# Top-2-of-8 expert gates from one exponential, with their shares on GpSimd, in a four-layer kernel

## The chip, the cores and the metric

The kernel runs on one core of one Trainium2 chip. The metric is the device time of one execution in microseconds (us). The core's engines are TensorE (PE in the rows; PEld is its weight load), VectorE (DVE), ScalarE (ACT), GpSimd (POOL) and SyncE (SP). Each works through its own program in order, and they wait for each other on semaphores.

## The reference, cut to what matters

The input x has shape (8, 32, 16, 16): 2048 tokens of 32 channels. Four layers follow each other, each a spatial mixer and a feed-forward part with a residual and a normalisation ahead of it. The feed-forward parts of layers 0 and 2 are the ones that are changed here, with the same code:

```
router_probs = softmax(x @ router_w + router_b)            # 8 experts a token
top_p, top_i = top_k(router_probs, 2)
top_p = top_p / sum(top_p)
expert_out = einsum("bnd,edc->bnec", x, expert_w) + expert_b
gathered = take_along_axis(expert_out, top_i)               # 2 of 8
return einsum("bnk,bnkc->bnc", top_p, gathered)
```

With l1 and l2 the two largest logits of a token, the two gates are 1/(1+e) and e/(1+e), where e = exp(l2 - l1). On equal logits the lower index wins.

## The kernel before, in words

Tokens lie on the 128 partitions, 16 tokens to each, so logits and gates are 128x128 tiles (16 tokens by 8 experts) and a value for each token is a 128x16 tile. The stage `top2` runs twice, as turn 0 (layer 0, from about 34 us) and turn 1 (layer 2, from about 332 us). Everything is synchronised by hand; the order on an engine is the order of its program.

- TensorE (L1213 to L1259): bias and router (L1215, L1219), the first half of the eight experts' outputs (`experts(0)`, L1230, into banks 2 to 5), the residual (L1114), `experts(1)` into the same banks once ScalarE has copied the first half out, `FILL_GATES` = 4 fill matmuls (L1110, results unused; a fill appears as two instructions), the transpose of the gates `GW` (L1243), the expert biases (L1246), and then four groups `pair` 0 to 3 (L1255, 8 instructions each), which sum the weighted experts in PSUM. Each pair has `FILL_PAIR` = 2 fills ahead of it. Pair p waits for the halved products 2p+1 and 2p+2.
- VectorE (L765 to L803): subtracts each token's maximum (L772, L773), finds the first maximum as a one-hot mask `S1` (L775 to L777; `keys` makes ties unique), masks it out (L778), finds the second in `S2` in the same manner (L779 to L783), adds the masks (L784), multiplies by the exponentials `EX` (L786), sums, inverts and scales (L787 to L789). Most of these are tied by `link`, a semaphore that the engine raises and waits for itself. Then come eight products of expert outputs with gates (L798): four from the copy `EXB` in SBUF (RINGS in the rows) and four from PSUM. The last one is halved on VectorE too (L803): halving adds the columns of four experts to those of the other four.
- GpSimd (L382 to L387): halves products 1 to 7, each as soon as it is there (`weighed`), and raises `halved`.
- ScalarE (L482 to L493): `keep(0)` (L485) copies a bank of expert outputs, then the exponential of the whole 128x128 tile (L489), `keep(1)` to `keep(3)`, and the copy of the turned gates (L493).

Behind the stage stands a normalisation: VectorE's L716 sums the first half after pair 1 and the second half after pair 3, then L721, ScalarE L427, L725, ScalarE L431, L728 and L729, while TensorE runs fills until they are there. The tiles `mean`, `var`, `sd` and `s16` (128x16) are work space that normalisations share.

Of the kernel before, what the change touches and what calls it, by code (L numbers as in the profile page):

```python
# [46 lines left out]
FILL_LAST = 1  # L47
FILL_TAIL, FILL_HATS = 12, 2
FILL_KEYS = 3
FILL_GATES, FILL_PAIR = 4, 2  # L50
FILL, FILL_EC = (13, 18, 12, 6, 5, 9, 12, 8), 2
FILL_HOP, FILL_PROB, FILL_DRAIN = 2, 8, 3
GROUPS3 = 8
# [70 lines left out]
def metaformer(nc, x_in, cst_in, wa_in, wb_in, wc_in, wd_in, out):  # L124
# [3 lines left out]
    with ExitStack() as ctx:  # L128
# [93 lines left out]
        def cv(name, n, c=0, p0=0, np_=P):  # L222
            return cst[p0:p0 + np_, CST[name] + c:CST[name] + c + n]
# [22 lines left out]
            sem(n) for n in ("att_ready", "att_turned", "attc_ready", "u_done"))  # L246
        routed, gate_ready, ex_ready, expert_done, expert_kept, weighed = (
            sem(n) for n in ("routed", "gate_ready", "ex_ready", "expert_done", "expert_kept", "weighed"))
        halved, last_halved, mixed_done = sem("halved"), sem("last_halved"), sem("mixed_done")
        pa_set, h_turned, ht_ready = sem("pa_set"), sem("h_turned"), sem("ht_ready")  # L250
        gw_ready, gw_turned, gwt_ready = (sem(n) for n in ("gw_ready", "gw_turned", "gwt_ready"))
# [81 lines left out]
        def _(pool):  # L333
# [47 lines left out]

            def top2(turn):  # L382

                for s in range(NT // 2 - 1):
                    pool.wait_ge(weighed, turn * 8 + s + 1)
                    first, last = (view(PR, s * 512 + o, [[256, 2], [1, 128]]) for o in (0, 128))
                    pool.tensor_tensor(first, first, last, ALU.add).then_inc(halved, 1)  # L387
# [27 lines left out]
        def _(act):  # L415
# [66 lines left out]
            def top2(turn):  # L482
                def keep(s):
                    act.wait_ge(expert_done, turn * 8 + s + 1)
                    act.activation(view(EXB, s * 512, [[1, 512]]), bank[2 + s][:, :], ACT.Copy).then_inc(expert_kept, 1)  # L485

                keep(0)
                act.wait_ge(gate_ready, turn + 1)
                act.activation(EX[:, :], LG[:, :], ACT.Exp).then_inc(ex_ready, 1)  # L489
                for s in range(1, B4):  # L490
                    keep(s)
                act.wait_ge(gw_turned, turn + 1)
                act.activation(GT[:, 0:P], bank[1][:, 0:P], ACT.Copy).then_inc(gwt_ready, 1)  # L493
# [197 lines left out]
        def _(dve):  # L691
            links = [0]

            def link(ins):

                links[0] += 1
                ins.then_inc(dve_chain, 1)
                dve.wait_ge(dve_chain, links[0])
# [66 lines left out]
            def top2(turn):  # L765

                by_e = lambda t: view(t, 0, [[E8, NT], [1, E8]])
                one = lambda t: view(t, 0, [[1, NT], [0, E8]])
                keys = view(cst, CST["keys"], [[0, NT], [1, E8]])
                dve.wait_ge(routed, turn + 1)  # L770
                routes = view(bank[1], 0, [[E8, NT], [1, E8]])
                link(dve.tensor_reduce(s16[:, :], routes, AX.X, ALU.max))  # L772
                dve.tensor_tensor(by_e(LG), routes, one(s16), ALU.subtract).then_inc(gate_ready, 1)  # L773
                dve.wait_ge(gate_ready, turn + 1)
                link(dve.scalar_tensor_tensor(by_e(KEY), by_e(LG), 0.0, keys, ALU.is_ge, ALU.mult))  # L775
                link(dve.tensor_reduce(s16[:, :], by_e(KEY), AX.X, ALU.max))
                link(dve.tensor_tensor(by_e(S1), by_e(KEY), one(s16), ALU.is_equal))  # L777
                link(dve.scalar_tensor_tensor(by_e(KEY), by_e(S1), -BIG, by_e(LG), ALU.mult, ALU.add))  # L778
                link(dve.tensor_reduce(s16[:, :], by_e(KEY), AX.X, ALU.max))  # L779
                link(dve.tensor_tensor(by_e(S2), by_e(KEY), one(s16), ALU.is_equal))  # L780
                link(dve.tensor_tensor(by_e(KEY), by_e(S2), keys, ALU.mult))
                link(dve.tensor_reduce(s16[:, :], by_e(KEY), AX.X, ALU.max))
                link(dve.tensor_tensor(by_e(S2), by_e(KEY), one(s16), ALU.is_equal))  # L783
                link(dve.tensor_tensor(by_e(S1), by_e(S1), by_e(S2), ALU.add))  # L784
                dve.wait_ge(ex_ready, turn + 1)
                link(dve.tensor_tensor(by_e(GW), by_e(S1), by_e(EX), ALU.mult))  # L786
                link(dve.tensor_reduce(s16[:, :], by_e(GW), AX.X, ALU.add))  # L787
                link(dve.reciprocal(mean[:, :], s16[:, :]))
                dve.tensor_tensor(by_e(GW), by_e(GW), one(mean), ALU.mult).then_inc(gw_ready, 1)  # L789
                dve.wait_ge(gw_ready, turn + 1)  # L790
                for s in range(NT // 2):
                    if s < B4:
                        dve.wait_ge(expert_kept, turn * B4 + s + 1)
                        outputs = view(EXB, s * 512, [[256, 2], [C, E8], [1, C]])
                    else:
                        dve.wait_ge(expert_done, turn * 8 + s + 1)
                        outputs = view(bank[2 + s - B4], 0, [[256, 2], [C, E8], [1, C]])
                    dve.tensor_tensor(view(PR, s * 512, [[256, 2], [C, E8], [1, C]]), outputs,  # L798
                                      view(GW, (s // 4 * 8 + s % 4) * E8, [[4 * E8, 2], [1, E8], [0, C]]),
                                      ALU.mult).then_inc(weighed, 1)  # L800
                dve.wait_ge(weighed, turn * 8 + 8)
                first, last = (view(PR, 7 * 512 + o, [[256, 2], [1, 128]]) for o in (0, 128))
                dve.tensor_tensor(first, first, last, ALU.add).then_inc(last_halved, 1)  # L803

            def expert_choice(turn, w, at):
                dve.wait_ge(ec_logits, turn + 1)
# [294 lines left out]
        def _(pe):  # L1101
# [10 lines left out]
            def residual(bk, col, x0, n):  # L1112

                pe.matmul(bk[:, col:col + n], ident, XT[:, x0:x0 + n], start=True, stop=False, skip_group_check=True)  # L1114
# [98 lines left out]
            def top2(turn, w, at, nx):  # L1213
# [23 lines left out]
                    pe.wait_ge(xt_kept, 5)  # L1237
                for bh in range(NBH):
                    residual(moe_out[bh][0], 0, bh * NPIX, NPIX)
                experts(1)  # L1240
                keep_warm(bank[0], FILL_GATES)
                pe.wait_ge(gw_ready, turn + 1)
                pe.transpose(bank[1][:, 0:P], GW[:, :], ident).then_inc(gw_turned, 1)  # L1243
                pe.wait_ge(gwt_ready, turn + 1)
# [1 line left out]
                    pe.matmul(moe_out[bh][0][:, 0:NPIX], GT[:, 0:P], w_(w, at["eb"] + bh * NPIX, NPIX), start=False, stop=False,  # L1246
                              skip_group_check=True)
                for pair in range(4):
                    keep_warm(bank[0], FILL_PAIR)
                    bh, at_col = pair // 2, pair % 2 * 2 * C  # L1250
                    pe.wait_ge(halved, turn * 7 + min(2 * pair + 2, 7))
                    if pair == 3:
                        pe.wait_ge(last_halved, turn + 1)
                    for e in range(E8 // 2):
                        ins = pe.matmul(view(moe_out[bh][0], at_col, [[P, 2], [C, 2], [1, C]]), ident,  # L1255
                                        view(PR, pair * 1024 + e * C, [[256, 2], [512, 2], [1, C]]), start=False,
                                        stop=(e == E8 // 2 - 1), skip_group_check=True)
                    if pair % 2:
                        ins.then_inc(mixed_done, 1)  # L1259
# [541 lines left out]
```

## Time and profile before

| | |
|---|---|
| median of 3 runs | 425.0 us (424.41 to 425.51) |
| profiled execution | 425.13 us |
| its span, first to last instruction | 423.3 us |
| mean granted TensorE clock | 0.988 of full speed |
| busy in the span | TensorE 90%, VectorE 79%, ScalarE 68%, GpSimd 39% |

The span leaves out what lies around the first and last instruction, 1.83 us here. A busy share is that of the whole span, and TensorE's holds its fills. In a row of the timeline the first number is the start, the second the time from there to the end of the group.

### The profile page before, as it was taken

The numbers are of one execution on the slowest core, as the hardware profiler recorded it, in microseconds if no ns is written. First come the engines' busy times: TensorE is split into PE (matmuls) and PEld (weight loads), VectorE is DVE, ScalarE is ACT, GpSimd is POOL, SyncE is SP. The second block draws the span as 40 slices with busy tenths as digits, with TensorE's granted clock in tenths as the row PEclk, the third lists the DMA queues.
The fourth block names the chain that finished last, engine by engine and source line by source line (L and its number), as shares of the span: only waits on it lengthen the run. The fifth ranks groups of instructions, "written<-read, shape, count | busy, mean of one in ns | idle before, by whom it ended". The sixth has DMA issues, their size and how long they took to land.

```text
span 423.3 us, 9885 instructions
## 1 busy us (share of the span) xinstructions
PE 381.8 (90%) x4014; PEld 260.3 (61%) x4014; DVE 332.9 (79%) x660; ACT 289.6 (68%) x514; POOL 166.1 (39%) x138
## 2 busy tenths in 40 slices
PE   6789999989899998989999988899999899898897
PEld 5576943223237756666677666667679686555575
DVE  3869697999973486999998678899996775999441
ACT  4845296998936568997751688988712537899471
POOL 5002300000000068789996477999992050000000
PEclk9988999999999999999999999999999899999999
DMA  7300040000015000000000000000000000000000
GB/s 295 137 2 0 2 96 2 2 0 2 2 32 241 2 2 2 2 2 3 2 2 0 2 2 4 1 2 2 2 2 2 0 2 1 2 2 2 2 2 26
DMA packets 1629, 9.29 MB, mean 22 GB/s; under 512 B 208, under 2 KB 976, under 8 KB 1104
## 3 DMA queue, kind: packets, MB, share of 16 engines
q1 hardware_dynamic: 1440, 8.59, 5.7%
q8 instruction: 32, 0.52, 0.5%
q14 instruction: 13, 0.11, 0.1%
q10 hardware_dynamic: 144, 0.07, 0.1%
HBM read 7.40 MB, written 0.26 MB: 18 GB/s over the span
## 4 chain that ended last, share of the span: by engine, by line
PE 33%; DVE 29%; ACT 18%; POOL 11%; issue 7%; DMA 1%; DVEq 0%; SPq 0%; ACTq 0%; POOLq 0%
PE bank L1379 6%; DVE wb L962 4%; ACT RINGS L662 4%; POOL wb L371 4%; PE bank L1110 4%; ACT RINGS L590 3%; PE bank L1457 3%; PE bank L1602 2%; DVE RINGS L868 2%; ACT RINGS L593 2%; DVE PRD L962 2%; DVE RINGS L859 2%; PE bank L1582 2%; POOL RINGS L387 2%; POOL PRD L371 2%
## 5 line engine op out<-in xcount | busy, mean ns | idle before, releaser
L1457 PE MATMUL bank<-VB,RINGS 64*128 64x144 f32 x1152 | 93.3, 298 | 5.7 <-DVE VB L953 1.8
L1457 PEld LDWEIGHTS bank<-VB,RINGS 64*128 64x128 f32 x1152 | 75.5, 186 | 27.7 <-issue 10.7
L1110 PE MATMUL bank<-cst 128*128 128x128 f32 x442 | 62.6, 285 | 0.0
L1110 PEld LDWEIGHTS bank<-cst 128*128 128x128 f32 x442 | 55.8, 195 | 5.8 <-issue 3.4
L354 POOL TENSOR_TENSOR HY<-OM,cst 128x324 f32<-128x324 f32 x16 | 11.6, 749 | 116.3 <-DVE LXA L915 112.5
L962 DVE TENSOR_TENSOR PRD<-bank,HY 128x864 f32<-128x864 f32 x48 | 50.1, 1050 | 6.4 <-PE bank L1457 6.4
L590 ACT ACTIVATE RINGS<-bank,cst 128x768 f32<-128x768 f32 x48 | 42.5, 886 | 17.0 <-PE bank L1440 17.0
L962 DVE TENSOR_TENSOR wb<-bank,HY 128x864 f32<-128x864 f32 x48 | 50.4, 1050 | 4.4 <-PE bank L1457 4.3
L593 ACT ACTIVATE RINGS<-RINGS,cst 128x768 f32<-128x768 f32 x48 | 44.9, 936 | 1.6
L531 ACT ACTIVATE RINGS<-PRD,wb 128x2048 f32<-128x2048 f32 (+1 forms) x21 | 39.5, 1919 | 4.5 <-PE bank L1379 3.5
L1379 PE MATMUL bank<-RINGS,cst 128*32 128x512 f32 x336 | 39.7, 594 | 2.4 <-DVE RINGS L868 2.0
L1440 PE MATMUL bank<-RINGS,cst 32*128 32x256 f32 x288 | 34.0, 424 | 6.3 <-ACT RINGS L590 6.1
L371 POOL TENSOR_TENSOR wb<-wb 128x864 f32<-128x864 f32 x16 | 32.5, 2037 | 7.6 <-DVE wb L962 7.6
L371 POOL TENSOR_TENSOR PRD<-PRD 128x864 f32<-128x864 f32 x16 | 32.5, 2032 | 1.6 <-DVE PRD L962 1.6
L387 POOL TENSOR_TENSOR RINGS<-RINGS 128x256 f32<-128x256 f32 x14 | 12.5, 926 | 51.8 <-DVE RINGS L798 51.8
L662 ACT ACTIVATE RINGS<-RINGS,nm 128x256 f32<-128x256 f32 x64 | 31.5, 497 | 1.3 <-DVE nm L1065 1.3
L1379 PEld LDWEIGHTS bank<-RINGS,cst 128*32 128x32 f32 x336 | 10.3, 110 | 28.6 <-issue 18.2
L427 ACT ACTIVATE SQ<-XN 128x256 f32<-128x256 f32 x16 | 6.0, 417 | 31.3 <-DVE XN L721 31.3
L1602 PE MATMUL bank<-cst,RINGS 128*128 128x128 f32 x128 | 20.8, 286 | 4.9 <-ACT RINGS L662 4.4
L1065 DVE CUSTOM_DVE_ANT_0 RINGS<-bank,wd 128x256 f32<-128x256 f32 x64 | 22.7, 421 | 2.8 <-PE bank L1582 2.8
L380 POOL TENSOR_TENSOR PRD<-PRD 128x432 f32<-128x432 f32 (+1 forms) x16 | 24.8, 1574 | 0.0
L363 POOL TENSOR_TENSOR HY<-HY,OM 128x324 f32<-128x324 f32 x32 | 23.7, 763 | 1.0 <-ACT HY L582 0.9
(277 smaller groups left out, 704.9 us busy)
## 6 DMA issues: line engine op xcount, KB each, us to landing
wd<-in_wd SPq DMA_DIRECT2D x1, 2793.0 KB, 10.6
wb<-in_wb SPq DMA_DIRECT2D x1, 2112.0 KB, 10.2
wc<-in_wc SPq DMA_DIRECT2D x1, 1027.0 KB, 12.2
cst<-in_cst SPq DMA_DIRECT2D x1, 766.0 KB, 5.6
PRD<-PRD SPq DMA_DIRECT2D x1, 324.0 KB, 3.5
PRD<-PRD SPq DMA_DIRECT2D x1, 323.9 KB, 4.7
PRD<-PRD SPq DMA_DIRECT2D x1, 323.8 KB, 5.5
XC<-in_x SPq DMA_DIRECT2D x2, 128.0 KB, 2.5
```

What stands on the lines that cost most here:

```text
L371: pool.tensor_tensor(second, second, first, ALU.add).then_inc(paired, 1)
L380: pool.tensor_tensor(second, second, third, ALU.add).then_inc(paired, 1)
L531: return act.activation(out, x, ACT.Abs, scale=-1.0, bias=view(wb, WB["lw"] + 9 * g + tap, [[1, 1]]))
L590: act.activation(view(HX, hx, [[NPIX, 3], [1, NPIX]]), view(bank[4], 0, [[512, 3], [1, NPIX]]), ACT.Abs, bias=cv("mx", 1)).then_inc(abs_do ...
L593: act.activation(view(HX, hx, [[1, 3 * NPIX]]), view(HX, hx, [[1, 3 * NPIX]]), ACT.Relu, scale=-1.0, bias=cv("one", 1)).then_inc(hat_ready, 1)
L662: ins = act.activation(view(SM3, at, [[1, 256]]), view(SM3, at, [[1, 256]]), ACT.Exp, scale=-1.0, bias=nm[:, u:u + 1], accum_out=rs[:, u:u ...
L962: dve.tensor_tensor(view(prd(i, half), t * TRIO, [[3 * COLS, GP], [6 * NR, CG], [1, 6 * NR]]), view(bank[q % 2 * 2], 0, [[512, GP], [6 * N ...
L1110: pe.matmul(bk[:, 0:P], ident, ident, start=True, stop=True)
L1379: ins = pe.matmul(bank[2][32 * j:32 * j + 32, :], cv(rep, 32, 28 - 4 * g), two_images(slot, j), start=(n == 0), stop=(n == len(PE_JOBS) - ...
L1440: pe.matmul(bank[4 + quad][:, 0:NPIX], cv("select", P, t * P, 32 * quad, 32), view(LXT, i % 2 * NPIX, [[1, NPIX]], 32 * quad, 32), start=T ...
L1457: ins = pe.matmul(view(bank[q % 2 * 2 + gp], k3 * NR, [[3 * NR, 2 * CG], [1, NR]]), view(HX, b % 2 * HXN + (3 * t + k3) * NPIX + half * P, ...
L1602: ins = pe.transpose(turned3_bank[s % 3][:, (2 * kt + j) * P:(2 * kt + j + 1) * P], view(SM3, s % 6 * 512 + (2 * j + kt) * P, [[1, P]]), i ...
```

## The change

VectorE's reduction for the second maximum writes `var` and raises `second_ready`. ScalarE takes the exponential of that 128x16 tile alone (e, since the first maximum was subtracted), waits for it, and adds one. VectorE inverts that into `mean` between two steps of its search for the second mask. GpSimd makes the two shares: `sd` = e/(1+e), and `S1` times 1/(1+e) in place. VectorE ends with `S2` times `sd` plus `S1`. GpSimd halves products 1 to 6 and VectorE 7 and 8. On TensorE three fills stand ahead of `experts(1)` where four stood behind it, and pairs 0 and 3 lose their two fills each.

```diff
-FILL_GATES, FILL_PAIR = 4, 2
+FILL_GATES, FILL_PAIR, ON_POOL = 3, (0, 2, 2, 0), 6
@@ gpsimd, top2
-                for s in range(NT // 2 - 1):
+                by_e = view(S1, 0, [[E8, NT], [1, E8]])
+                pool.wait_ge(ratio_ready, turn + 1)
+                pool.tensor_tensor(sd[:, :], EX[:, 0:NT], mean[:, :], ALU.mult).then_inc(shares_ready, 1)
+                pool.tensor_tensor(by_e, by_e, view(mean, 0, [[1, NT], [0, E8]]), ALU.mult).then_inc(shares_ready, 1)
+                for s in range(ON_POOL):
@@ scalar, top2
                 keep(0)
-                act.wait_ge(gate_ready, turn + 1)
-                act.activation(EX[:, :], LG[:, :], ACT.Exp).then_inc(ex_ready, 1)
+                act.wait_ge(second_ready, turn + 1)
+                act.activation(EX[:, 0:NT], var[:, :], ACT.Exp).then_inc(ex_ready, 1)
+                act.wait_ge(ex_ready, 2 * turn + 1)
+                act.activation(EX[:, NT:2 * NT], EX[:, 0:NT], ACT.Identity, bias=cv("one", 1)).then_inc(ex_ready, 1)
@@ vector, top2
+                dve.tensor_reduce(var[:, :], by_e(KEY), AX.X, ALU.max).then_inc(second_ready, 1)
+                dve.wait_ge(second_ready, turn + 1)
+                link(dve.tensor_tensor(by_e(S2), by_e(KEY), one(var), ALU.is_equal))
+                link(dve.tensor_tensor(by_e(KEY), by_e(S2), keys, ALU.mult))
+                dve.wait_ge(ex_ready, 2 * turn + 2)
+                dve.reciprocal(mean[:, :], EX[:, NT:2 * NT]).then_inc(ratio_ready, 1)
                 link(dve.tensor_reduce(s16[:, :], by_e(KEY), AX.X, ALU.max))
                 link(dve.tensor_tensor(by_e(S2), by_e(KEY), one(s16), ALU.is_equal))
-                link(dve.tensor_tensor(by_e(KEY), by_e(S2), keys, ALU.mult))
-                link(dve.tensor_reduce(s16[:, :], by_e(KEY), AX.X, ALU.max))
-                link(dve.tensor_tensor(by_e(S2), by_e(KEY), one(s16), ALU.is_equal))
-                link(dve.tensor_tensor(by_e(S1), by_e(S1), by_e(S2), ALU.add))
-                dve.wait_ge(ex_ready, turn + 1)
-                link(dve.tensor_tensor(by_e(GW), by_e(S1), by_e(EX), ALU.mult))
-                link(dve.tensor_reduce(s16[:, :], by_e(GW), AX.X, ALU.add))
-                link(dve.reciprocal(mean[:, :], s16[:, :]))
-                dve.tensor_tensor(by_e(GW), by_e(GW), one(mean), ALU.mult).then_inc(gw_ready, 1)
+                dve.wait_ge(shares_ready, 2 * turn + 1)
+                link(dve.tensor_tensor(by_e(GW), by_e(S2), one(sd), ALU.mult))
+                dve.wait_ge(shares_ready, 2 * turn + 2)
+                dve.tensor_tensor(by_e(GW), by_e(GW), by_e(S1), ALU.add).then_inc(gw_ready, 1)
@@
-                dve.wait_ge(weighed, turn * 8 + 8)
-                first, last = (view(PR, 7 * 512 + o, [[256, 2], [1, 128]]) for o in (0, 128))
-                dve.tensor_tensor(first, first, last, ALU.add).then_inc(last_halved, 1)
+                for s in range(ON_POOL, NT // 2):
+                    dve.wait_ge(weighed, turn * 8 + s + 1)
+                    first, last = (view(PR, s * 512 + o, [[256, 2], [1, 128]]) for o in (0, 128))
+                    dve.tensor_tensor(first, first, last, ALU.add).then_inc(last_halved, 1)
@@ tensor, top2
+                keep_warm(bank[0], FILL_GATES)
                 experts(1)
-                keep_warm(bank[0], FILL_GATES)
@@
                 for pair in range(4):
-                    keep_warm(bank[0], FILL_PAIR)
+                    keep_warm(bank[0], FILL_PAIR[pair])
                     bh, at_col = pair // 2, pair % 2 * 2 * C
-                    pe.wait_ge(halved, turn * 7 + min(2 * pair + 2, 7))
                     if pair == 3:
-                        pe.wait_ge(last_halved, turn + 1)
+                        pe.wait_ge(last_halved, 2 * (turn + 1))
+                    else:
+                        pe.wait_ge(halved, turn * ON_POOL + 2 * pair + 2)
```

## Rows read from the trace of the kernel before

**Rows 1.** The page's first part: the span, and busy time of each engine.
```profile
span 423.3 us, 9885 instructions
PE 381.8 (90%) x4014; PEld 260.3 (61%) x4014; DVE 332.9 (79%) x660; ACT 289.6 (68%) x514; POOL 166.1 (39%) x138
```

**Rows 2.** Chain that ended last, turn 0: start, duration, engine, tile, line, count.
```profile
40.15 4.00 POOL RINGS L387 x4
...
44.20 1.16 PE bank L1255 x8
...
45.80 0.92 PE bank L1255 x8
46.72 0.45 PE bank L1110 x4
47.17 0.91 PE bank L1255 x8
```

**Rows 3.** Timeline of VectorE, turn 0; in brackets idle time and who ended it.
```profile
34.15 0.29 DVE L772 TENSOR_REDUCE s<-bank 128x16 f32<-128x128 f32 x1
...
36.11 0.29 DVE L779 TENSOR_REDUCE s<-KEY 128x16 f32<-128x128 f32 x1
...
37.73 0.29 DVE L784 TENSOR_TENSOR S<-S 128x128 f32<-128x128 f32 x1
...
38.99 0.29 DVE L789 TENSOR_TENSOR GW<-GW,mean 128x128 f32<-128x128 f32 x1
39.31 3.56 DVE L798 TENSOR_TENSOR RINGS<-RINGS,GW 128x512 f32<-128x512 f32 x4
...
45.30 0.49 DVE L803 TENSOR_TENSOR RINGS<-RINGS 128x256 f32<-128x256 f32 x1
```

**Rows 4.** Timeline of GpSimd, turn 0.
```profile
40.15 6.22 POOL L387 TENSOR_TENSOR RINGS<-RINGS 128x256 f32<-128x256 f32 x7 [34.22 <-DVE RINGS L798]
```

**Rows 5.** Timeline of VectorE and ScalarE, turn 1.
```profile
334.69 0.29 DVE L782 TENSOR_REDUCE s<-KEY 128x16 f32<-128x128 f32 x1
...
333.69 0.60 ACT L485 ACTIVATE RINGS<-bank 128x512 f32<-128x512 f32 x1 [1.65 <-PE bank L1230]
334.19 0.30 ACT L489 ACTIVATE EX<-LG 128x128 f32<-128x128 f32 x1
```

**Rows 6.** Groups by line and shape, ScalarE: busy us, mean ns of one, idle before.
```profile
L478 ACT ACTIVATE e<-den 128x16 f32<-128x16 f32 x1 | 0.2, 203 | 0.0
```

**Rows 7.** Groups by line, GpSimd, same columns.
```profile
L371 POOL TENSOR_TENSOR wb<-wb 128x864 f32<-128x864 f32 x16 | 32.5, 2037 | 7.6 <-DVE wb L962 7.6
L354 POOL TENSOR_TENSOR HY<-OM,cst 128x324 f32<-128x324 f32 x16 | 11.6, 749 | 116.3 <-DVE LXA L915 112.5 <-DVE LXA L948 3.9
L1795 POOL MEMSET const-float32-0.0<- 128x1 f32 x1 | 0.1, 106 | 0.2 <-issue 0.2
```

**Rows 8.** Single lines' instructions: shortest, median, longest ns; first and last start.
```profile
L387 POOL TENSOR_TENSOR RINGS<-RINGS x14: 722/900/1173, 40.2 to 343.1; 128x256 f32<-128x256 f32 x14
...
L798 DVE TENSOR_TENSOR RINGS<-RINGS,GW x8: 684/951/1214, 39.3 to 339.3; 128x512 f32<-128x512 f32 x8
```

**Rows 9.** Timeline of TensorE, turn 0.
```profile
37.73 1.50 PE L1230 MATMUL bank<-wb,XNC 32*128 32x256 f32 x16
39.16 1.16 PE L1110 MATMUL bank<-cst 128*128 128x128 f32 x8
40.15 0.27 PE L1243 MATMUL bank<-cst,GW 128*128 128x128 f32 x1
40.79 1.13 PE L1246 MATMUL bank<-wb,GT 128*128 128x256 f32 x4 [0.37 <-ACT GT L493]
```

**Rows 10.** Stretches of 1 us: busy PE, PEld, DVE, ACT, POOL; clock; DMA.
```profile
36.00:37.00 1.00, 1.00 (x3) 0.82 (x4) 0.90 (x4) 1.00 (x4) 0.00 (x0) 0.50 0.00 0
...
40.00:41.00 1.00, 0.63 (x5) 0.40 (x5) 1.00 (x3) 0.52 (x2) 0.85 (x1) 1.00 0.00 0
45.00:46.00 1.00, 1.00 (x12) 1.00 (x10) 0.97 (x3) 0.00 (x0) 1.00 (x2) 1.00 0.00 0
```

More of the change, by code:

```diff
@@ L248, in metaformer @@
             sem(n) for n in ("routed", "gate_ready", "ex_ready", "expert_done", "expert_kept", "weighed"))
+        second_ready, ratio_ready, shares_ready = sem("second_ready"), sem("ratio_ready"), sem("shares_ready")
         halved, last_halved, mixed_done = sem("halved"), sem("last_halved"), sem("mixed_done")
```

## The prediction

> **What bounds the kernel now.** I read the page's first part, then the chain of waits over the stage `top2`, then each engine's timeline there, and last the rows that price the new instructions. The first part says only that no engine fills the span: TensorE 90% with its fills, VectorE 79% [rows 1]. So the stage's own chain has to be read. In turn 0 VectorE runs alone from L772 at 34.15 to the end of L789, and the first product starts at 39.31 [rows 3]. That is 5.16 us for 16 small instructions, most of them 0.29 long and 0.32 to 0.33 apart: L779 at 36.11 and L784 at 37.73 are five steps apart, 0.324 each [rows 3]. Behind the first product GpSimd takes over: four halvings in 4.00 us, from 40.15 to 44.15 [rows 2]. Behind the fourth TensorE takes over without a gap: pair 1 at 44.20, two fills (0.45; the same two stand at 45.35), pair 2 at 45.80 (0.92), two fills again, pair 3 at 47.17 (0.91), up to 48.08 [rows 2]. These three stretches are on the path that sets the end; turn 1 has the same chain (its products start 5.16 after its L772, too), so each term below counts twice.
>
> **VectorE's search: 16 instructions become 14.** Gone are the addition of the masks, the multiplication by `EX`, the sum over experts and the last scaling; added are `S2` times `sd` and the final addition. The reciprocal moves ahead of L782. Two steps of 0.325 fewer are 0.65, if none of the new waits is felt. Measured from L772 as zero: the second maximum ends at 2.25, the two mask steps stand at 2.28 and 2.60, the reciprocal at 2.93.
>
> The first new wait is for ScalarE. A 128x16 exponential took 203 ns [rows 6]; I take the same for the addition of one. Each hop costs 0.03, the gap between two linked VectorE steps. In turn 0 the exponential starts at 36.43, both are done by 36.89, and the reciprocal wants them at 37.08: 0.19 to spare. In turn 1 ScalarE is late: `keep(0)` starts at 333.69 and the next instruction only at 334.19 [rows 5]. From there 0.20, 0.03, 0.20 and 0.03 give 334.65, and the reciprocal would start where L782 stood, 334.69 [rows 5]. It just fits, so I charge nothing; if each ScalarE instruction took the 0.30 of L489 [rows 5], turn 1 would lose 0.16. `keep(1)` to `keep(3)` move back by up to 0.5, but `experts(1)`, which waits for them, moves back by 0.74 too (below).
>
> The second new wait is for GpSimd, which otherwise stood idle for 34.22 us here [rows 4]. No row shows these two shapes there. From below: 324 columns took 749 ns and 864 took 2037, so 2.39 ns a column, and 128 columns would be 0.28; a one-column memset took 0.11 [rows 7]. From above: the shortest 256-column addition, 0.72, for each [rows 8]. I take 0.15 and 0.35, nearest to half of the 256-column row, as the larger widths show cost that goes with the width. GpSimd starts a hop of 0.15 after its releaser (first product 39.31 plus 0.684, halving at 40.15 [rows 3, 4, 8]). The reciprocal ends at 3.18, so the shares are there at 3.48 and 3.83. VectorE wants the first at 3.86 and the second at 4.18, after L782 and L783 have run: 0.35 to spare. Products would start at 4.51 instead of 5.16.
>
> What this leaves out is that both engines then use SBUF. Where they did so before, both lost: products took a median of 951 ns against 684 at the shortest, halvings 900 and up to 1173 against 722 [rows 8]. The second share (3.48 to 3.83) lies over the second mask (3.53). If the mask waits it out, the chain loses 0.30 and the gain is 0.35; if neither is held up, it is 0.65. I take the middle, 0.50, since I can't say which starts first.
>
> This is also a rule of the Trainium skill, and one that speaks against this change: the page "SBUF — State Buffer", section "SBUF: two separate sides", calls the port pair shared by VectorE and GpSimd "an exclusive lock", taken for a whole instruction by a VectorE instruction with two SBUF inputs against a GpSimd one that reads SBUF. The contended rows above lose about what such alternation would take. By the rule the gain is the 0.35 and the kernel ends near 423.4; without it 0.65 and 422.8.
>
> **TensorE ahead of the pairs.** Three fills now stand before `experts(1)`. Eight fill instructions stood from 39.16 until the transpose at 40.15, 0.99, so six take 0.74, and `experts(1)` moves from 37.73 to 38.47; the eight behind it are gone [rows 9]. The transpose comes 0.25 earlier, at 39.90, and gates are ready at 38.8: the transpose never waits. The biases end at 41.67 instead of 41.92 [rows 9]. Pair 0 needs halvings 1 and 2, due near 40.15 + 2.00 - 0.50 = 41.65. It starts at 41.7 without its two fills, ends at 42.7, pair 1's fills end at 43.2, and pair 1 waits for halving 4 at 43.65. So the path still runs through GpSimd, with 0.45 to spare on TensorE; the fills moved and those dropped ahead of pair 0 are worth nothing by themselves. If that cover went, their price would be what exceeds 0.45.
>
> **From halving 4 to the end.** With everything 0.50 earlier pair 1 starts at 43.70, pair 2 at 43.70 + 1.15 + 0.45 = 45.30. It needs halving 6: the last three of seven took 2.22 of the 6.22 [rows 2, 4], 0.74 each, so halving 6 stood at 45.63 and comes at 45.13. Pair 2 ends at 46.22 and pair 3 follows at once, its fills gone, if the two halvings on VectorE are done. The products end near 45.30 - 0.50 = 44.80 [rows 3], and two halvings at 0.49 end at 45.78, or 45.5 when they overlap like other neighbours; even held up once by GpSimd's sixth (0.27, as above) they are at 46.05, 0.17 before they are needed. So the moved halving costs nothing, the lost seventh halving of GpSimd gives nothing, and the two fills give 0.45. VectorE's first sum behind pair 1 starts up to 0.1 later than its old 45.7, but the second, which sets the end, still waits for pair 3. Pair 3 ends at 46.22 + 0.91 = 47.13 instead of 48.08.
>
> **The sum.** 0.50 + 0.45 = 0.95 a turn, 1.9 for both. Behind the stage everything waits for pair 3 and moves with it; fills that follow start at pair 3's end, too. No wait in either stage is for a transfer from memory. The profiled execution took 425.13, so it becomes 423.2; it stands 0.13 above the median 425.0, so I predict 423.1.
>
> **Rivals.**
> - *The shares come late.* GpSimd's start on a new instruction shape, or its hop, may cost far more than the width says. With 0.72 for each, the second is there at 4.77, the search gains 0.06, and only the fills' 0.45 stays: 0.5 a turn, 424.0. For: no row has an instruction this small with two inputs. Against: cost goes with the width between 324 and 864 columns [rows 7].
> - *The end of the stage moves to another engine.* If VectorE's two halvings, pair 2's wait for halving 6, or TensorE's later `experts(1)` end last, the dropped fills give nothing: 0.5 a turn, 424.0. For: spares are only 0.17 to 0.45. Against: each was worked out with its bound.
> - *The other side: TensorE's clock.* It stood at half (1.2 of 2.4 GHz) over the middle of both stages, as at 36 to 37 us [rows 10], although TensorE was busy then; in the stretch before it, it had idled. The change takes five fills from each turn, and around the pairs TensorE now waits where it filled. Should the clock fall in the pairs as it did there, the 3.4 us from pair 1 to pair 3 are bound by TensorE and would take up to 3.4 longer; even half of that, 1.7, beats the 0.95: +0.75 a turn, 426.5. It decides once more than 0.95 us of work is lost to the half clock from pair 1 on. Against: at 40 to 41 us TensorE was busy for only 0.63 and the clock stayed full, as it did through the pairs [rows 10].
> - *Both engines' use of SBUF, either way.* If the second mask waits for the share in both turns, the gain is 0.35 + 0.45 = 0.80 a turn, 423.4 (0.25 of the chance, since the contended rows [rows 8] lean that way); if it is never held up, 1.1 a turn, 422.8 (0.15).
>
> **How the numbers follow.** The forecast with its own spread (gain 1.5 to 2.2, the last rival's 0.25 and 0.15 in it) gets 0.64; late shares 0.13, another end of the stage 0.13, the clock 0.10. What a measurement can tell from no change is 0.3%, 1.3 us, so the middle two count as within 0.3% but for a part near the border: faster 0.67, same 0.23, slower 0.10. The range takes in the top gain less 0.6 for the spread of runs (before: 424.41 to 425.51), 422.2, and both middle rivals with that spread, 424.9; the clock lies outside.
>
> **What would show it.** Right: products start 4.5 to 4.8 us after L772's counterpart; the reciprocal follows its predecessor without idle time in both turns; GpSimd's shares take 0.1 to 0.2 and 0.3 to 0.5 us; the chain goes from halving 4 through pairs 1, 2 and 3 with a single pair of fills between 1 and 2 and none before 3. Wrong: idle time of VectorE before the final addition (shares), of TensorE before pair 3 (halvings on VectorE) or pair 2 (GpSimd's sixth), or a clock below full from pair 1 on.

## The result: 0.42% faster, and the profile after

The changed kernel has a median of 423.74 us over 12 runs, beside 425.16 for the kernel before on the same chip; the ratio is 0.9958 (0.9945 to 0.9972), which is 1.8 us. Timed again later, beside other kernels, it gave 0.9958 (0.9944 to 0.9971) and a median of 423.14. The forecast was 1.9 us and 423.1. One of the 12 runs of the change took 519.74 us at a mean clock of 0.653; runs over 1.5% above a kernel's fastest, this one and three of gates_only below, are left out of the ratios but not of the medians. The profiled execution has a span of 422.2 us, 1.1 less than before [rows 1].

The timeline of the changed kernel, turn 0, VectorE (DVE), then GpSimd (POOL), then ScalarE (ACT): start, time to the end of the group, engine, line.

```profile
33.88 0.29 DVE L779 TENSOR_REDUCE s<-bank 128x16 f32<-128x128 f32 x1
...
35.84 0.29 DVE L786 TENSOR_REDUCE var<-KEY 128x16 f32<-128x128 f32 x1
...
36.48 0.29 DVE L789 TENSOR_TENSOR KEY<-S,cst 128x128 f32<-128x128 f32 x1
36.92 0.25 DVE L791 RECIPROCAL mean<-EX 128x16 f32<-128x16 f32 x1
37.09 0.23 DVE L792 TENSOR_REDUCE s<-KEY 128x16 f32<-128x128 f32 x1
37.35 0.34 DVE L793 TENSOR_TENSOR S<-KEY,s 128x128 f32<-128x128 f32 x1
37.73 0.38 DVE L795 TENSOR_TENSOR GW<-S,sd 128x128 f32<-128x128 f32 x1
38.14 0.29 DVE L797 TENSOR_TENSOR GW<-GW,S 128x128 f32<-128x128 f32 x1
38.47 3.55 DVE L806 TENSOR_TENSOR RINGS<-RINGS,GW 128x512 f32<-128x512 f32 x4
...
37.33 0.22 POOL L387 TENSOR_TENSOR sd<-EX,mean 128x16 f32<-128x16 f32 x1 [31.39 <-DVE mean L791]
37.51 0.45 POOL L388 TENSOR_TENSOR S<-S,mean 128x128 f32<-128x128 f32 x1
39.24 5.42 POOL L392 TENSOR_TENSOR RINGS<-RINGS 128x256 f32<-128x256 f32 x6 [1.28 <-DVE RINGS L806]
...
36.27 0.21 ACT L494 ACTIVATE EX<-var 128x16 f32<-128x16 f32 x1
36.51 0.31 ACT L496 ACTIVATE EX<-EX,cst 128x16 f32<-128x16 f32 x1
```

The same kernel in turn 1, VectorE, then its sum behind pair 3 in turn 0 and in turn 1:

```profile
330.50 0.29 DVE L779 TENSOR_REDUCE s<-bank 128x16 f32<-128x128 f32 x1 [2.02 <-PE bank L1228]
...
334.92 3.56 DVE L806 TENSOR_TENSOR RINGS<-RINGS,GW 128x512 f32<-128x512 f32 x4
...
46.81 0.42 DVE L723 TENSOR_REDUCE s<-bank 128x8 f32<-128x256 f32 x1 [1.19 <-PE bank L1265]
...
343.26 0.42 DVE L723 TENSOR_REDUCE s<-bank 128x8 f32<-128x256 f32 x1 [1.19 <-PE bank L1265]
```

The first product starts 38.47 - 33.88 = 4.59 us after the stage's start, against 5.16 [rows 3]; in turn 1 it is 334.92 - 330.50 = 4.42. The reciprocal (L791) starts 0.44 after L789 rather than 0.33: ScalarE's addition took 0.31. The next reduction starts 0.17 behind it, less than a linked step, since nothing waits for the reciprocal there. The second mask takes 0.34 and the multiplication 0.38 instead of 0.29: these two stand beside the 128x128 share on GpSimd (37.51 to 37.96). The final addition finds its share there.

The chain that ended last in the changed kernel, same stage: start, duration, engine, tile, line, count.

```profile
39.24 4.06 POOL RINGS L392 x4
...
43.34 1.16 PE bank L1265 x8
44.50 0.45 PE bank L1119 x4
44.95 1.83 PE bank L1265 x16
```

Two later stretches of 4 us of the same execution: busy PE, PEld, DVE, ACT, POOL, then the clock, then the share and rate of DMA.

```profile
359.26:363.26 4.00, 3.15 (x24) 2.04 (x24) 2.93 (x11) 3.42 (x14) 0.00 (x0) 0.77 0.00 0
363.26:367.26 4.00, 3.67 (x34) 2.23 (x31) 3.83 (x18) 2.80 (x10) 0.00 (x0) 0.80 0.01 2
```

Halving 4 ends 4.83 us after the first product's start, as before (4.84 [rows 2, 3]), and pairs 2 and 3 are one group of 16 with no fills between. From here on a stage is measured from the first reduction of `top2` to VectorE's sum behind pair 3. It was 13.95 us in both turns before (in turn 0 from 34.15 [rows 3] to 48.10, the line below of VectorE's timeline); it is 46.81 - 33.88 = 12.93 and 343.26 - 330.50 = 12.76 now, 2.21 less together.

```profile
48.10 0.42 DVE L716 TENSOR_REDUCE s<-bank 128x8 f32<-128x256 f32 x1 [1.97 <-PE bank L1255]
```

The span shrank by only 1.1. Turn 0 begins 0.27 earlier, the stretch between the turns is the same to 0.03, and the stretch behind turn 1 is 1.35 longer: there TensorE's clock fell to half in this execution (means 0.77 and 0.80 above), in attention code that the change doesn't touch, where the profile before has 1.00 throughout. A run's time moves with such falls. Of eighteen runs of the kernel before whose mean clock was 1.000, sixteen took 424.10 to 424.42 and the other two 424.79 and 424.95; the one such run of the change took 422.23. So the gain is read from the ratio over many runs and from the stages, not from two spans.

### The profile page after: what moved, and what is told of

It is laid out like the page before. It is cut to its first block, busy times and chain, and to the rows that moved or that the text cites. A ratio compares the mean times of both kernels' runs of the same rounds, so it can differ in the third digit from the quotient of the medians.

```text
span 422.2 us, 9849 instructions
## 1 busy us (share of the span) xinstructions
PE 380.1 (90%) x3994; PEld 258.7 (61%) x3994; DVE 332.5 (79%) x658; ACT 290.2 (69%) x516; POOL 165.6 (39%) x140
## 4 chain that ended last, share of the span: by engine, by line
PE 34%; DVE 28%; ACT 18%; POOL 11%; issue 7%; DMA 1%; DVEq 0%; SPq 0%; ACTq 0%
PE bank L1389 6%; DVE wb L971 4%; ACT RINGS L669 4%; POOL wb L372 4%; PE bank L1119 3%; PE bank L1467 3%; ACT RINGS L597 3%; PE bank L1612 2%; PE bank L1592 2%; DVE RINGS L877 2%; DVE PRD L971 2%; DVE RINGS L868 2%; ACT RINGS L600 2%; POOL RINGS L392 2%; POOL PRD L372 2%
## 5 line engine op out<-in xcount | busy, mean ns | idle before, releaser
L1119 PE MATMUL bank<-cst 128*128 128x128 f32 x422 | 59.5, 284 | 0.0
L1119 PEld LDWEIGHTS bank<-cst 128*128 128x128 f32 x422 | 53.4, 195 | 5.3 <-issue 2.8
L1450 PEld LDWEIGHTS bank<-RINGS,cst 32*128 32x128 f32 x288 | 15.1, 182 | 13.2 <-issue 8.6
```

The source lines that it names most:

```text
L1119: pe.matmul(bk[:, 0:P], ident, ident, start=True, stop=True)
L1450: pe.matmul(bank[4 + quad][:, 0:NPIX], cv("select", P, t * P, 32 * quad, 32), view(LXT, i % 2 * NPIX, [[1, NPIX]], 32 * quad, 32), start=T ...
```

## The experiments

Each ratio is against the kernel before, run beside it on the same chip, with its 95% interval; the rows come from several chips. "Stage" is as above, turn 0 and turn 1 of one profiled execution.

| kernel | first product after | stage | median us | ratio |
|---|---|---|---|---|
| before | 5.16, 5.16 | 13.95, 13.95 | 424.9 to 425.4 | 1 |
| the change | 4.59, 4.42 | 12.93, 12.76 | 423.74 | 0.9958 (0.9945 to 0.9972) |
| the change again | 4.48, 4.42 | 12.81, 13.30 | 423.14 | 0.9958 (0.9944 to 0.9971) |
| fills_only | 5.15, 5.16 | 14.54, 13.49 | 424.35 | 1.0005 (0.9984 to 1.0026) |
| gates_only | 4.47, 4.42 | 16.55, 14.95 | 428.61 | 1.0044 (1.0010 to 1.0077) |
| gates_fills_ahead | 4.47, 4.42 | 13.26, 14.10 | 424.38 | 0.9974 (0.9959 to 0.9990) |
| gates_keeps_first | 5.13, 5.08 | 13.93, 13.87 | 425.63 | 1.0011 (0.9988 to 1.0034) |
| seven_on_pool | 4.48, 4.57 | 13.38, 12.91 | 424.19 (one run) | |
| shares_on_dve | 4.62, 4.77 | 13.36, 13.12 | 423.67 | 0.9959 (0.9942 to 0.9976) |
| no_pair_fills | 4.47, 4.57 | 12.80, 12.91 | 423.17 | 0.9962 (0.9948 to 0.9976) |
| pair0_whole | 4.48, 4.43 | 11.75, 11.72 | 420.99 | 0.9927 (0.9902 to 0.9953) |
| pair0_shares_dve | 4.62, 4.78 | 13.35, 12.91 | 421.62 | 0.9925 (0.9898 to 0.9951) |
| pair0_keep1 | 4.48, 5.06 | 12.90, 12.93 | 422.67 | 0.9934 (0.9907 to 0.9960) |

The runs whose mean clock was 1.000 show the kernels without falls of the clock: 423.70, 423.74 and 423.80 for fills_only, 424.57 to 425.39 (four) for gates_keeps_first, 423.15 and 423.23 for gates_fills_ahead, 422.23 for the change, 422.12 and 422.16 for shares_on_dve, beside 424.10 to 424.42 for nearly all of the kernel before.

**The fills alone.**

```diff
-FILL_GATES, FILL_PAIR = 4, 2
+FILL_GATES, FILL_PAIR = 3, (0, 2, 2, 0)
...
+                keep_warm(bank[0], FILL_GATES)
                 experts(1)
-                keep_warm(bank[0], FILL_GATES)
```

> The kernel before with the change's fills alone (three ahead of experts(1), none ahead of pairs 0 and 3); gates, shares and halvings as before. The stage is measured from the start of VectorE's first reduction of top2 to the start of its sum behind pair 3: 13.95 us in both turns before, 12.93 and 12.76 with the whole change. Theory (only the fills ahead of pair 3 were on the path): 13.5 in both turns, 0.9 us off the kernel, ratio near 0.998. Rival (the fills hid a wait, for GpSimd's seventh halving or VectorE's last): 13.95, ratio 1.000. Rival (fewer fills lower the clock): a granted clock below 1.0 from pair 1 on and a stage above 14.5.

Turn 1 came as the theory said, 13.49. Turn 0 took 14.54, and the kernel gained nothing that can be measured. Stretches of 1 us of fills_only, turn 0 (busy PE first, the clock third from the end):

```profile
38.55:39.55 1.00, 0.41 (x3) 0.01 (x1) 0.90 (x4) 0.00 (x0) 0.00 (x0) 1.00 0.00 0
39.55:40.55 1.00, 0.46 (x2) 0.27 (x3) 0.97 (x3) 0.44 (x2) 0.00 (x1) 1.00 0.00 0
...
41.55:42.55 1.00, 0.00 (x1) 0.00 (x0) 1.00 (x2) 0.32 (x2) 1.00 (x2) 1.00 0.00 0
42.55:43.55 1.00, 0.79 (x3) 0.79 (x4) 1.00 (x2) 0.00 (x0) 1.00 (x2) 0.55 0.00 0
43.55:44.55 1.00, 1.00 (x7) 1.00 (x6) 1.00 (x3) 0.00 (x0) 1.00 (x3) 0.50 0.00 0
```

The gates still come at 5.15, so with no fills behind `experts(1)` TensorE stands idle for them and then for halving 2 (busy 0.41, 0.46 and 0.00), and the clock falls to half just as the pairs begin. Its three runs without such a fall were 0.3 to 0.7 below the kernel before, where the theory had 0.9. This is the rival of the prediction on the other side, in a kernel with the change's fills but not its gates.

**The gates alone.**

```diff
-FILL_GATES, FILL_PAIR, ON_POOL = 3, (0, 2, 2, 0), 6
+FILL_GATES, FILL_PAIR, ON_POOL = 4, (2, 2, 2, 2), 7
...
-                keep_warm(bank[0], FILL_GATES)
                 experts(1)
+                keep_warm(bank[0], FILL_GATES)
...
-                        pe.wait_ge(last_halved, 2 * (turn + 1))
+                        pe.wait_ge(halved, turn * ON_POOL + 7)
+                        pe.wait_ge(last_halved, turn + 1)
```

> The changed kernel with the old fills (four behind experts(1), two ahead of each pair) and seven halvings on GpSimd: the new search for gates alone. Theory (the gain of the search passes through the halvings to the end unchanged): the first product starts 4.59 and 4.42 us after the stage's start as with the whole change, against 5.16 before, and the stage takes 13.4 and 13.2; 1.3 us off the kernel, ratio near 0.997. Rival (the transpose and the biases on TensorE are then last, since the four fills stand before the transpose): pair 1 starts no earlier than 10.05 behind the stage's start and the stage stays at 13.95.

The first product came 0.7 earlier and the kernel got slower. The rival named the right engine, not the size. Timeline of gates_only, turn 0, TensorE and then ScalarE:

```profile
35.45 0.69 PE L1239 MATMUL bank<-wb,XNC 32*128 32x256 f32 x2
36.85 2.15 PE L1239 MATMUL bank<-wb,XNC 32*128 32x256 f32 x14 [0.71 <-ACT RINGS L490]
38.93 2.08 PE L1119 MATMUL bank<-cst 128*128 128x128 f32 x8
...
41.59 2.07 PE L1255 MATMUL bank<-wb,GT 128*128 128x256 f32 x4 [0.37 <-ACT GT L500]
...
34.47 0.60 ACT L490 ACTIVATE RINGS<-bank 128x512 f32<-128x512 f32 x1 [0.58 <-PE bank L1239]
35.76 0.22 ACT L494 ACTIVATE EX<-var 128x16 f32<-128x16 f32 x1 [0.69 <-DVE var L786]
...
36.22 1.55 ACT L490 ACTIVATE RINGS<-bank 128x512 f32<-128x512 f32 x3
```

Stretches of 1 us of gates_only, turn 0, same columns as above:

```profile
35.49:36.49 1.00, 0.65 (x3) 0.25 (x2) 0.89 (x4) 0.70 (x3) 0.00 (x0) 1.00 0.00 0
36.49:37.49 1.00, 0.64 (x3) 0.45 (x4) 0.93 (x4) 1.00 (x3) 0.63 (x2) 1.00 0.00 0
...
38.49:39.49 1.00, 1.00 (x8) 0.62 (x4) 1.00 (x3) 0.00 (x0) 0.76 (x1) 0.64 0.00 0
39.49:40.49 1.00, 1.00 (x7) 1.00 (x6) 1.00 (x2) 0.00 (x0) 1.00 (x2) 0.50 0.00 0
...
44.49:45.49 1.00, 1.00 (x7) 1.00 (x6) 0.00 (x0) 0.00 (x0) 0.53 (x1) 0.50 0.00 0
```

Here the clock is full at the stage's start, unlike in the profile before [rows 10], so TensorE and ScalarE are early. ScalarE then waits 0.69 for the second maximum, with the copies of banks 1 to 3 queued behind that wait. `experts(1)` waits for those copies: TensorE idles 0.71 in the middle of it, seen as busy 0.65 and 0.64 in two stretches, and its clock falls to half from 38.7. The eight fill instructions behind `experts(1)` then take 2.08 instead of 1.16, the biases 2.07 instead of 1.13 [rows 9], and pairs start late. The path runs through TensorE. GpSimd and VectorE, where the gain is, are done by 45.1. Not every run goes like this: four of the twelve took 424.35 to 424.73, the other eight 427.39 to 431.25, and the profile is of one of the eight.

Two experiments take this apart. The first only puts three fills ahead of `experts(1)`:

```diff
-FILL_GATES, FILL_PAIR, ON_POOL = 4, (2, 2, 2, 2), 7
+FILL_GATES, FILL_PAIR, ON_POOL = 3, (2, 2, 2, 2), 7
...
+                keep_warm(bank[0], FILL_GATES)
                 experts(1)
-                keep_warm(bank[0], FILL_GATES)
```

> gates_only with three fills ahead of experts(1) instead of four behind it; two fills ahead of each pair and seven halvings on GpSimd as before. gates_only had a median of 428.6 us and stages of 16.55 and 14.95: TensorE stood idle ahead of experts(1) (0.71 us, behind ScalarE's copies, which the exponential's wait had pushed back) and its clock fell to half from 5 us into the stage. Theory (the fills ahead of experts(1) cover that wait and keep the clock up): stages of 13.2 to 13.4, median 423.9, ratio 0.997. Rival (gates_only was slow for another reason, the place of the fills has no part in it): median 428, ratio 1.004.

The ratio is 0.9974, as the theory had it (0.997); the two intervals don't overlap. Its turn 0 takes 13.26; in turn 1 (14.10) the clock fell to half from 336.4 in spite of the fills, so they make a fall rarer or later, they don't exclude it. The second leaves the fills and moves ScalarE's copies ahead of its wait:

```diff
                 keep(0)
+                for s in range(1, B4):
+                    keep(s)
                 act.wait_ge(second_ready, turn + 1)
                 ...
-                for s in range(1, B4):
-                    keep(s)
```

> gates_only with ScalarE copying all four banks (keep(0) to keep(3)) before it waits for the second maximum. Theory (the copies queued behind ScalarE's new wait are what makes TensorE idle): no idle time of TensorE ahead of experts(1) and a full clock through the pairs, while the reciprocal comes up to 0.9 us later: first product 5.2 to 5.4 us after the stage's start, stages of 14.0 to 14.2, median 425.3, ratio 1.001. Rival (another cause): the same half clock from 5 us into the stage and a median of 428 or more.

The ratio (1.0011) came as the theory said, the first product (5.13 and 5.08) and the stages (13.93 and 13.87) about a tenth of a microsecond below what it gave, and the profiled clock stayed full. With the copies ahead of the wait TensorE no longer idles ahead of `experts(1)`: the queue behind ScalarE's new wait is thus what makes it idle. The fall of the clock after it is what the rows show in each such execution; that the idle time causes the fall is supported by both edits that remove it, in one profile each.

**The moved halving and the remaining fills.** The change with seven halvings on GpSimd:

```diff
-FILL_GATES, FILL_PAIR, ON_POOL = 3, (0, 2, 2, 0), 6
+FILL_GATES, FILL_PAIR, ON_POOL = 3, (0, 2, 2, 0), 7
...
-                        pe.wait_ge(last_halved, 2 * (turn + 1))
+                        pe.wait_ge(halved, turn * ON_POOL + 7)
+                        pe.wait_ge(last_halved, turn + 1)
```

> The changed kernel with seven halvings on GpSimd and one on VectorE, as before; gates and fills as changed. Theory (the moved halving is worth nothing): stages of 12.9 and 12.8 us as with the whole change. Rival (without the two fills the seventh halving on GpSimd would end last): pair 3 waits for GpSimd, stages longer by 0.1 to 0.5.

Its turn 1 has 12.91. In turn 0 (13.38) the clock fell over the biases. In both, pairs 2 and 3 are one gapless group of 16, so pair 3 didn't wait for the seventh halving. TensorE was late for other reasons in both turns, so the change's own times decide: there pair 3 starts at about 44.95 + 0.91 = 45.86, 7.39 behind the first product, and a seventh halving on GpSimd would be done before that: in turn 0 here it ended 7.06 behind the first product (39.56 + 6.29 - 38.79). Moving it is worth nothing. And the change without fills ahead of any pair:

```diff
-FILL_GATES, FILL_PAIR, ON_POOL = 3, (0, 2, 2, 0), 6
+FILL_GATES, FILL_PAIR, ON_POOL = 3, (0, 0, 0, 0), 6
```

> The changed kernel without any fills ahead of the pairs. Pair 2 then waits for GpSimd's halving 6, which came 0.29 before pair 2 started. Theory (the two fills ahead of pair 2 are on the path for what halving 6 leaves): stages 0.24 shorter, 12.7 and 12.5, the kernel 0.5 us faster than the change, ratio 0.995. Rival (with fewer fills TensorE idles for halvings and its clock falls more often): a ratio above 0.997 and a spread of runs as that of the fills alone (423.7 to 428.1).

Stages of 12.80 and 12.91 and a ratio of 0.9962: neither the half microsecond nor the loss came. The chain of no_pair_fills, turn 0:

```profile
39.24 5.43 POOL RINGS L392 x6
...
44.72 2.07 PE bank L1265 x16
```

It goes from halving 6 straight to pairs 2 and 3, 0.23 earlier than their 44.95 in the change. But these 16 instructions now take 2.07 instead of 1.83: a group that TensorE has waited for takes 1.16, one that follows others 0.91, as pairs 1 and 3 show at the full clock [rows 2]. The wait for halving 6 costs what the dropped fills save.

**The shares on VectorE.**

```diff
-                pool.tensor_tensor(sd[:, :], EX[:, 0:NT], mean[:, :], ALU.mult).then_inc(shares_ready, 1)
-                pool.tensor_tensor(by_e, by_e, view(mean, 0, [[1, NT], [0, E8]]), ALU.mult).then_inc(shares_ready, 1)
...
+                dve.wait_ge(ratio_ready, turn + 1)
+                dve.tensor_tensor(sd[:, :], EX[:, 0:NT], mean[:, :], ALU.mult).then_inc(shares_ready, 1)
+                dve.tensor_tensor(by_e(S1), by_e(S1), one(mean), ALU.mult).then_inc(shares_ready, 1)
                 link(dve.tensor_tensor(by_e(S2), by_e(KEY), one(s16), ALU.is_equal))
```

> The changed kernel with both shares computed on VectorE instead of GpSimd. Theory (GpSimd's shares are hidden but for 0.14 us of contention): two more VectorE steps, 0.20 + 0.33, less 0.14: first product at 4.9 us instead of 4.5, stages longer by 0.35 to 0.4, median 0.7 us above the whole change's 423.7. Rival (TensorE's experts(1), transpose and biases end last ahead of the pairs, gates have time to spare): stages unchanged and a median of 423.7.

The ratio is 0.9959, as the rival had it; the theory's 0.7 us would be 0.9975, which lies at the edge of the interval. Closer are the runs at a mean clock of 1.000: 422.12 and 422.16, where the change took 422.23. So the rival holds for the time, on few runs; the stages (13.36 and 13.12) did grow, with TensorE at half clock for part of both. Timeline of shares_on_dve, VectorE, turn 0:

```profile
37.36 0.23 DVE L788 TENSOR_REDUCE s<-KEY 128x16 f32<-128x128 f32 x1
37.62 0.17 DVE L790 TENSOR_TENSOR sd<-EX,mean 128x16 f32<-128x16 f32 x1
37.71 0.28 DVE L791 TENSOR_TENSOR S<-S,mean 128x128 f32<-128x128 f32 x1
37.91 0.28 DVE L792 TENSOR_TENSOR S<-KEY,s 128x128 f32<-128x128 f32 x1
38.23 0.29 DVE L794 TENSOR_TENSOR GW<-S,sd 128x128 f32<-128x128 f32 x1
```

Two pieces of its chain that ended last, turn 0:

```profile
37.62 2.10 PE bank L1238 x14
...
40.35 2.08 PE bank L1254 x4
```

The two added instructions, on which nothing waits at once, cost 0.09 and 0.20 from start to start, not 0.53, and the mask and the multiplication are back at 0.28 and 0.29 as GpSimd no longer works beside them. The first product comes 0.14 later than in the change's later profile (4.48) in turn 0 and 0.35 in turn 1, where 0.16 of it is the reciprocal's wait for ScalarE. In this execution that isn't on the path: ahead of the pairs the path ran through `experts(1)`, transpose and biases on TensorE, the biases at half clock (2.08 instead of 1.13).

**Where the stage is bound now, and a faster version.** If GpSimd's four halvings hold up pair 1 while TensorE waits, then TensorE can sum all eight experts of pair 0 itself:

```diff
-FILL_GATES, FILL_PAIR, ON_POOL = 3, (0, 2, 2, 0), 6
+FILL_GATES, FILL_PAIR, ON_POOL = 3, (0, 0, 0, 0), 6
...
-                for s in range(ON_POOL):
+                for s in range(2, ON_POOL):
...
+                    elif pair:
+                        pe.wait_ge(halved, turn * (ON_POOL - 2) + 2 * pair)
                     else:
-                        pe.wait_ge(halved, turn * ON_POOL + 2 * pair + 2)
-                    for e in range(E8 // 2):
+                        pe.wait_ge(weighed, turn * 8 + 2)
+                    n = E8 if pair == 0 else E8 // 2
+                    for e in range(n):
```

> The changed kernel, but pair 0 sums all eight experts on TensorE (16 instructions instead of 8) straight from the products, so GpSimd halves only products 3 to 6, and no pair has fills. Theory (halving 4 on GpSimd is what ends last ahead of pair 1, and TensorE idles meanwhile): the path runs through TensorE from the biases on, 1.84 + 3 x 0.92 us of pairs from 7.3 behind the stage's start: a stage of 11.9 and 11.8, 1.0 a turn less than the whole change, 2.0 for the kernel, ratio to before near 0.990. Rival (halving 4 is not on the path, the pairs are bound elsewhere): stages of 12.9 and 12.8 and a ratio of 0.996. Rival (without fills the clock falls): clock below 1.0 in the pairs, stages above 13.

The stages are 11.75 and 11.72, about 1.1 shorter than with the change, as the theory said. The ratio is 0.9927, where it had 0.990: six of the ten runs took 420.18 to 421.27, the other four 422.62 to 424.93, and no profile shows one of those four. It is faster than the kernel before; its interval just overlaps with that of the change. Timeline of pair0_whole, turn 0, VectorE and GpSimd:

```profile
38.36 2.50 DVE L806 TENSOR_TENSOR RINGS<-RINGS,GW 128x512 f32<-128x512 f32 x4
...
40.33 3.16 POOL L392 TENSOR_TENSOR RINGS<-RINGS 128x256 f32<-128x256 f32 x4 [2.48 <-DVE RINGS L806]
```

Its chain that ended last, turn 0:

```profile
39.98 1.13 PE bank L1255 x4
41.11 4.50 PE bank L1268 x40
```

The 40 pair instructions run without a gap behind the biases. The four products from SBUF take 2.50 instead of 3.55, since GpSimd begins behind the third instead of the first. Two variants of it. The first has the edit of shares_on_dve as well, and nothing else:

> pair0_whole with both shares on VectorE. pair0_whole had stages of 11.7 and a median of 420.99 and its path ran through ScalarE's copies, experts(1), transpose, biases and 40 pair instructions on TensorE. Theory (the gates have time to spare there): the first product starts 0.15 to 0.35 later and the stages stay at 11.7, ratio 0.993 as pair0_whole. Rival (the shares on GpSimd pay): stages of 11.9 to 12.1, ratio 0.994 or more.

The ratio agrees with the theory (0.9925). The profiled stages don't: 13.35 and 12.91, with 2.07 for the biases and 5.17 for the 40 pair instructions in turn 0, against 1.13 and 4.50 above. The clock stood at a mean of 0.57 from 40 to 44 us there. So this profile says nothing of the shares, and the ratio can't tell 0.2 us a turn. Its two fastest runs, 420.31 and 420.37, lie 0.1 to 0.2 above the two fastest of pair0_whole (420.18 and 420.19); which theory holds for this kernel stays open.

The second moves one copy ahead of ScalarE's wait:

```diff
                 keep(0)
+                keep(1)
                 act.wait_ge(second_ready, turn + 1)
                 ...
-                for s in range(1, B4):
+                for s in range(2, B4):
```

> pair0_whole with keep(1) moved ahead of ScalarE's wait for the second maximum, where ScalarE stood idle for 0.69 us. Theory (ahead of the pairs the path runs through the copies to experts(1)): experts(1) starts 0.5 us earlier, stages of 11.3 to 11.5 where the clock is full from the start, median near 420.2, ratio 0.990. Rival (where the clock is half at the start, keep(0) ends late and keep(1) pushes the exponential back by 0.5): stages of 12.0, median 421.5.

Here `experts(1)` ended 0.5 earlier in turn 0, yet biases and pairs met the half clock there (12.90). In turn 1 the clock was at half at the start, and the rival's mechanism came: the reciprocal waited 0.67 for ScalarE and the first product stood at 5.06, though the stage (12.93) was again bound by TensorE. At 0.9934 it is no better than pair0_whole.

**The change once more.**

> The changed kernel as it is, beside the others of this call. Its stages were 12.93 and 12.76 us, its first profile had TensorE's clock at half over both stages' first half. Expected: ratio 0.996 as before. If this profile has the full clock at the stage's start, the path ahead of the pairs should run through ScalarE's copies and experts(1) on TensorE, not through VectorE's search, as it did with the shares on VectorE; the theory that GpSimd's shares pay says that it runs through the search in either case.

The ratio repeats. Both turns began with the full clock, and the expectation was half wrong: turn 0 (12.81) ran through the search and GpSimd, turn 1 (13.30) through TensorE, where the clock fell over the biases. Its chain, turn 1:

```profile
336.40 2.08 PE bank L1255 x4
338.47 1.53 PE bank L1265 x8
```

A stretch of the same execution, the clock third from the end:

```profile
336.50:337.50 1.00, 1.00 (x3) 0.82 (x4) 1.00 (x2) 1.00 (x1) 1.00 (x2) 0.50 0.00 0
```

In the profiles of the change the two paths end about half a microsecond apart (12.76 and 13.30 in turn 1), and TensorE's clock decides between them.

## Why the prediction came out as it did, point by point

- **The total, 1.9 forecast: 1.8 by the ratio, and in part by luck.** The two stages together shrank by 2.21 in the first profile and by 1.79 in the later one. The search gave 0.31 more than forecast, and falls of the clock elsewhere, which the sum left at nothing, took time back (1.35 in the first profile). At a mean clock of 1.000 the change is 1.9 to 2.2 below the kernel before, in one run.
- **The chain from search through four halvings to the pairs: right.** The pieces have the predicted order, and halving 4 came 4.83 behind the first product.
- **VectorE's search, 0.50 forecast: 0.57 and 0.74.** The bound of 0.65 was too low for turn 1. The reciprocal was priced as a full step, but the reduction behind it doesn't wait for it and starts after 0.17, which gives back about 0.15 (0.33 for a linked step). In turn 0 ScalarE's addition took 0.31, not the 0.20 taken for it, and the reciprocal waited 0.11. The prediction had named 0.30 as the other price and set it against turn 1, where `keep(0)` was late; in this profile it was late in turn 0.
- **GpSimd's shares, 0.15 and 0.35: 0.22 and 0.45 to 0.47**, between the bounds and nearer the lower ones. Both were there in time. The hold-up of VectorE, 0.15 in the forecast, was 0.05 + 0.09 in turn 0 and 0.09 in turn 1, where the mask kept its 0.29. The 0.15 was the middle of two prices, so its size is luck. The "exclusive lock" of the Trainium skill's page "SBUF — State Buffer" ("SBUF: two separate sides") would have cost 0.30; here neither instruction beside the share waits for its end, and they lose a third of their length at most, so the measured 0.14 and 0.09 stand. The products do lose time beside GpSimd: four take 3.55 with it and 2.50 with little of it. That is 0.35 for each of the three that meet a halving, half of the 0.72 that a halving takes alone, so the prediction's remark that the contended rows lose about what alternation would take goes too far.
- **What the shares on GpSimd are worth: not forecast by itself, and nothing that the runs can tell**, as shares_on_dve shows.
- **From halving 4 to the end, 0.45 forecast: 0.43 and 0.45.** The moved halving is worth nothing, as said; halving 6 and VectorE's two halvings were in time.
- **The step that failed: "the fills moved and those dropped ahead of pair 0 are worth nothing by themselves".** It compared only due times at the clock of the profile at hand, where ScalarE was late anyway. The new wait on ScalarE pushes `keep(1)` to `keep(3)` back; this was seen, and covered by the moved fills, but the cover was priced at what exceeds 0.45. gates_only, without it, lost: stages of 16.55 and 14.95, a ratio of 1.0044 against 0.9974 with the fills ahead. The move is worth more than the search: without it the earlier gates lost time in eight of twelve runs.
- **The clock as the other side: it did not decide here, but it was nearer than 0.10 says.** With the change's fills and the old gates it came in the pairs (14.54), and with the change itself over the biases (13.30). The earlier gates shorten TensorE's wait, and the moved fills cover ScalarE's. Apart, the fills gave 1.0005 and the gates 1.0044; together they give 0.9958. The parts don't add, which the forecast's sum assumed. That an idle TensorE is what brings the half clock is argued from where it fell, not shown by itself.
- **Late shares, or another engine at the end:** the first did not come. The second came in turn 1 of the later profile, through TensorE ahead of the pairs, for 0.54.

## What to carry to other kernels

What follows comes from this one kernel. When a new wait is put on an engine, list what is queued behind it and who waits for that, at both clocks of TensorE: the queue that hides it in one profile may not in the next. Fills of TensorE belong where it would idle after the change, not where it idled before, so a change that moves a wait and one that moves the fills have to be tried together. And where a helper engine's halving is what TensorE waits for, TensorE doing the whole sum itself may be shorter.

## What the runs showed of the hardware that I had not expected

- A VectorE instruction of 128x128 on which nothing waits at once costs 0.20 us from start to start, a 128x16 one 0.09; the same 128x128 step tied to the next by its own semaphore costs 0.325. Of such a step 0.12 is this waiting.
- TensorE's granted clock fell to half (1.2 of 2.4 GHz) after stretches in which it was still busy for 0.64 of the time (gates_only), with idle pieces of no more than 0.71 us, and the fall reached work that followed without a gap. In the same kernel it came in one place in one run and in another in the next.
- At the full clock a group of eight matmul instructions of a pair takes 1.16 us after a wait and 0.91 behind others, so here a gap costs 0.25 beyond itself.
- On ScalarE a 128x16 exponential took 0.21 to 0.24 us and the addition of one, with a bias from SBUF, 0.31.
